# Local attention: turning the x of the tile two on in the middle of the tile instead of at its end

## The chip, the cores and the metric

The kernel runs on one core of a Trainium2 chip. The metric is the device time of one execution in microseconds (us), as the median of several runs. A core has five engines that run their own instruction streams in order and meet at semaphores: TensorE (PE, matrix products and transposes), VectorE (DVE), ScalarE (ACT), GpSimd (POOL) and SyncE (SP), which in this kernel issues nearly all the DMAs of the part in question.

## What is computed

The reference is a chain of four blocks over 4096 tokens of width 256: a long convolution, a mixture of experts, an attention over chunks, and a small transformer of two layers whose attention is local. The change touches the local attention of the last block, which is computed twice, once per layer. Cut to what matters:

```python
def _layer(x, wqkv, qs, ksc, wo, ...):
    h = shift_token(x)                    # second half of the columns comes from the token before
    q, k, v = split(h @ wqkv)             # 8 heads of 64
    q, k = rotary_xpos(l2norm(q) * qs, l2norm(k) * ksc)
    o = local_attention(q, k, v)          # windows of 128: each sees itself and the one before, masked softmax
    x = x + o @ wo
    ...                                   # then a gated feed-forward
```

## The kernel before

`window_attention` walks through 32 tiles of 128 tokens (one window each), two tiles per pass of a loop (`tile_pairs`): the first two and the last two tiles are written out, the rest runs in a hardware loop on each engine. The index `u` is the parity of the tile and picks one of two buffers (`x[u]`, `hT[u]`, `rot[u]` and so on). The order of work on each engine is written by hand in a function `tile`, and waits on counted semaphores tie the engines together; `wait(pe, pT_sb, t, p)` waits until the count of tile t has reached p.

On PE, tile t runs: the first half of its scores (`scores(t, 0)`, L622), the projection of k of the next tile (`project(t + 1, .., 1)`, L582), the second half of the scores, the turning of the first pair of probabilities (`pT_pair`, L635), the projection of q of the next tile, the second pair, the output projection of the tile before (L662), the third and fourth pair, the projection of v of the next tile (L590), the turning of the inverse sums (`turn_inv`, L657), the turning of q and k of the next tile (L601, L609), the product with v (L648), and last `turn_x(t + 2)`: two transposes (L572, L573) of x and of the shifted x of the tile two on, into the second bank of `ps_T`. The same bank takes the turned q and every second pair of probabilities.

ACT copies the turned x to `hT[u]` (`turned_h`, L366), between the copy of the turned q (L378) and the copy of v (L383). Before these it runs the exps (L393), the squares of k and q (L372) and the copies of the turned probabilities (L400); `turned_inv` (L405) copies the inverse sums. DVE masks the scores pair by pair (L502, bias in L508), scales the output of the tile before (L520), rotates and normalises k and q of the next tile (L456 to L485), takes the reciprocal of the sums (L514), adds the residual (L526) and copies the turned k (L492).

SP's stream is a single queue. Its step for tile t is, in this order: `reload(t, u)` waits for `hT_ps` and `rot_ready` of tile t and then issues three loads for tile t + 2, x (L251), x_shift (L252) and the rotary table rot (L253), which all count on `x_loaded[u]`; `write_inverse(t, u)` waits for `inv_sb` of tile t, ACT's copy of the inverse sums, and writes them to memory (L290); `store(t - 1)` (L260), `load_res(t + 1)` (L256); `spread` waits until the inverse sums are written and reads them back widened (L297, two DMAs). Steps 1 to 28 run in a loop of two steps. `turn_x` waits for the three loads of its tile, and for two copies that empty the bank it writes.

Of the kernel before, what the change touches and what calls it, by code (L numbers as in the profile page):

```python
# [18 lines left out]
TILES = TOKENS // P  # L19
# [24 lines left out]
def wait(engine, count, tile, k=None):  # L44
    engine.wait_ge(count.sem, count.at(tile, k))
# [88 lines left out]
def tile_pairs(engine, pairs, body):  # L134

    for u in (0, 1):  # L140
        body(u, u, 0, True)
    with engine.Fori(1, pairs - 1) as i:
        for u in (0, 1):
            body(i * 2 + u, u, i, True)
    for u in (0, 1):
        body(2 * (pairs - 1) + u, u, pairs - 1, u == 0)


def first(tile):

    return isinstance(tile, int) and tile == 0
# [16 lines left out]
def window_attention(s, banks, ident, w_qkv, w_o, weights_in, rotary, mask_dram, inv_rows):  # L168
# [43 lines left out]
    def at_layer(layer, s, before, x_in, x_out, qk_scale, prefetch):  # L212
# [9 lines left out]
        hT_ps, hT_sb, qk_ps, v_ps, v_sb = c("hT_ps"), c("hT_sb"), c("qk_ps", 2), c("v_ps"), c("v_sb")  # L222
# [3 lines left out]
        qT_ps, kT_ps, qT_sb, kT_sb = c("qT_ps"), c("kT_ps"), c("qT_sb"), c("kT_sb")  # L226
        s_ps, s_masked, bias_done = c("s_ps", 2), c("s_masked", HEADS), c("bias_done", PAIRS)
        exp_done, pT_ps, pT_sb, pv_done = c("exp_done", HEADS), c("pT_ps", PAIRS), c("pT_sb", PAIRS), c("pv_done")
# [3 lines left out]
        def turn(a):  # L232

            return 2 - a

        def before_last(t):
            return isinstance(t, int) and t == TILES - 2

# [120 lines left out]
        def scalar(act):  # L359
            for q in (hT_sb, v_sb, squared, qT_sb, exp_done, pT_sb, inv_sb):  # L360
                q.prime(act)

            def turned_h(t, u):
                wait(act, hT_ps, t)
                wait(act, v_ps, t - 2)
                act.copy(hT[u][:, :, :], ps_T[:, 1, 0:KT, :]).then_inc(hT_sb.sem, 1)  # L366

            def square(t, a):

                wait(act, normed2, t - 1, turn(a))  # L370
                wait(act, qk_ps, t, turn(a))
                act.activation(squares[:, a, :], ps_qk[:, a, :], ACT.Square, scale=(0.125, 1.0)[a])\  # L372
                    .then_inc(squared.sem, 1)

            def turned_q(t):
                wait(act, qT_ps, t)
                wait(act, s_ps, t - 1)
                act.copy(qT[:, :, :], ps_T[:, 1, :, :]).then_inc(qT_sb.sem, 1)  # L378

            def keep_v(t, u):  # L380
                wait(act, v_ps, t)
                wait(act, pv_done, t - 1)
                act.copy(v[:, u, :], ps_v[:, :]).then_inc(v_sb.sem, 1)  # L383

            def exps(t, u, p):
                wait(act, bias_done, t, p + 1)
                if p < 2:
                    wait(act, pT_ps, t - 1, p + 3)
                else:
                    wait(act, pT_ps, t, p - 1)  # L390
                for j in (0, 1):
                    h = 2 * p + j
                    act.activation(probs[:, p % 2, j, :], masked[:, p % 2, j, :], ACT.Exp,  # L393
                                   bias=bias[:, p, j:j + 1], scale=inv_norm[u][:, 0, h:h + 1],
                                   accum_out=total[u][:, h:h + 1]).then_inc(exp_done.sem, 1)

            def pT_copy(t, p):
                wait(act, pT_ps, t, p + 1)
                wait(act, pv_done, t - 1)
                act.copy(pT[:, p, :, :], ps_T[:, p % 2, :, :]).then_inc(pT_sb.sem, 1)  # L400

            def turned_inv(t, u):
                wait(act, inv_ps, t)
                wait(act, oT_done, t - 2)
                act.copy(inv_turned[u][:, :], ps_qk[0:HEADS, 0, 0:P]).then_inc(inv_sb.sem, 1)  # L405

            act.wait_ge(consts_set, memsets)
            turned_h(0, 0)
            for a in (1, 0):
                square(0, a)  # L410
            yield
            turned_q(0)
            turned_h(1, 1)
            keep_v(0, 0)
            yield

            def tile(t, u, i, more):
                exps(t, u, 0)
                exps(t, u, 1)
                if more:  # L420
                    square(t + 1, 1)
                pT_copy(t, 0)
                exps(t, u, 2)
                if more:
                    square(t + 1, 0)
                pT_copy(t, 1)
                exps(t, u, 3)
                pT_copy(t, 2)
                pT_copy(t, 3)
                turned_inv(t, u)  # L430
                if more:
                    turned_q(t + 1)
                if more and not before_last(t):
                    turned_h(t + 2, u)
                if more:
                    keep_v(t + 1, 1 - u)

            tile_pairs(act, TILES // 2, tile)
            yield

# [122 lines left out]
        def tensor(pe):  # L563
# [3 lines left out]
            def turn_x(t, u, i):  # L567

                pe.wait_ge(x_loaded[u], (i + 1) * 3 * DMA)
                wait(pe, qT_sb, t - 1)  # L570
                wait(pe, pT_sb, t - 2)
                pe.transpose(ps_T[:, 1, 0, :], x[u][:, 0:P], ident[:, :])  # L572
                pe.transpose(ps_T[:, 1, 1, :], x_shift[u][:, :], ident[:, :]).then_inc(hT_ps.sem, 1)  # L573

            def project(t, u, a):
                wait(pe, hT_sb, t)
                wait(pe, squared, t - 1, turn(a))
                wait(pe, sin_done, t - 1, turn(a))
                if a == 0:
                    wait(pe, inv_sb, t - 2)  # L580
                for k in range(KT):
                    mm = pe.matmul(ps_qk[:, a, :], hT[u][:, k, :], w_qkv[:, k, a * INNER:(a + 1) * INNER],  # L582
                                   start=(k == 0), stop=(k == KT - 1))
                mm.then_inc(qk_ps.sem, 1)
# [28 lines left out]
            def scores(t, b):  # L613

                if b == 0:
                    wait(pe, s_masked, t - 1)
                else:
                    wait(pe, s_masked, t, 4)
                for p in (2 * b, 2 * b + 1):
                    for j in (0, 1):  # L620
                        half = slice(j * HEAD_DIM, (j + 1) * HEAD_DIM)
                        mm = pe.matmul(ps_s[:, j, p % 2, :], qT[half, p, :],  # L622
                                       kT[half, p, :, :].rearrange("d a k -> d (a k)"), start=True, stop=True)
                mm.then_inc(s_ps.sem, 1)

            def pT_pair(t, p, more):
                wait(pe, exp_done, t, 2 * p + 2)
                if p == 0:
                    wait(pe, kT_sb, t)
                elif p == 1:  # L630
                    wait(pe, hT_sb, t + 1 if more else t)
                else:
                    wait(pe, pT_sb, t, p - 1)
                for n in range(4):
                    mm = pe.transpose(ps_T[:, p % 2, n, :], probs[:, p % 2, n // 2, (n % 2) * P:(n % 2 + 1) * P],  # L635
                                      ident[:, :])
                mm.then_inc(pT_ps.sem, 1)
# [21 lines left out]
            def project_out(t):  # L659
                wait(pe, oT_done, t)  # L660
                for n in range(PAIRS):
                    mm = pe.matmul(ps_y, oT[:, n, :], w_o[:, n, :], start=(n == 0), stop=(n == PAIRS - 1))  # L662
                mm.then_inc(y_ps.sem, 1)

            pe.wait_ge(consts_set, memsets)
            if before:
                before.read(pe, 1)
            turn_x(0, 0, 0)
            pe.wait_ge(weights_in, 2 * (layer + 1) * DMA)
            if before:  # L670
# [16 lines left out]
            def tile(t, u, i, more):  # L687
                wait(pe, qT_sb, t)
                wait(pe, kT_sb, t)
                scores(t, 0)  # L690
                if more:
                    project(t + 1, 1 - u, 1)
                scores(t, 1)
                pT_pair(t, 0, more)
                if more:
                    project(t + 1, 1 - u, 0)
                pT_pair(t, 1, more)
                if not first(t):
                    project_out(t - 1)
                pT_pair(t, 2, more)  # L700
                pT_pair(t, 3, more)
                if more:
                    project_v(t + 1, 1 - u)
                turn_inv(t, u)
                if more:
                    turn_q(t + 1)
                    turn_k(t + 1)
                values(t)
                if more and not before_last(t):
                    turn_x(t + 2, u, i + 1)  # L710

            tile_pairs(pe, TILES // 2, tile)
            yield
# [2202 lines left out]
```

## Time and profile before

| | |
|---|---|
| time, median of 3 runs | 2964.24 us (2964.08 to 2966.76) |
| the profiled execution | 2976.5 us, its span 2974.6 us |
| TensorE clock granted, mean of the span | 0.949 |
| PE busy | 2650.1 us, 89% of the span |
| DVE busy | 1575.6 us, 53% |
| ACT busy | 1148.5 us, 39% |
| local attention alone, layer 0 | about 1500 to 1910 us of the span |
| local attention alone, layer 1 | about 2270 to 2676 us of the span |

The page gives busy times of whole engines; the timeline of one engine gives start, duration and, in brackets, the idle time ahead of an instruction and what released it. Consecutive instructions of one line are merged into one row, whose last column is their number. A PE row's end is modelled, and rows of pipelined matmuls overlap. An SP row is the issue of a DMA; how long after that the data has landed is told for each line of code.

### The profile page before, as it was taken

The numbers are of one execution on the slowest core, as the hardware profiler recorded it, in microseconds if no ns is written. First come the engines' busy times: TensorE is split into PE (matmuls) and PEld (weight loads), VectorE is DVE, ScalarE is ACT, GpSimd is POOL, SyncE is SP. The second block draws the span as 40 slices with busy tenths as digits, with TensorE's granted clock in tenths as the row PEclk, the third lists the DMA queues.
The fourth block names the chain that finished last, engine by engine and source line by source line (L and its number), as shares of the span: only waits on it lengthen the run. The fifth ranks groups of instructions, "written<-read, shape, count | busy, mean of one in ns | idle before, by whom it ended". The sixth has DMA issues, their size and how long they took to land. (4 is left out here: it accounts for less than half of the span.)

```text
span 2974.6 us, 61037 instructions
## 1 busy us (share of the span) xinstructions
PE 2650.1 (89%) x20086; PEld 1931.0 (65%) x20087; DVE 1575.6 (53%) x4483; ACT 1148.5 (39%) x2676; POOL 549.3 (18%) x545
## 2 busy tenths in 40 slices
PE   3886677599999983999799999989989999998998
PEld 1456677599999982788566666656546666665565
DVE  4774443511111115899677777732327777774443
ACT  1660012022222222566466666621126666663111
POOL 0000021022222220111222222211112222221121
PEclk9998986599999996999899999999989999999999
DMA  2007745155555546222221111121111111111211
GB/s 61 29 14 224 207 148 174 51 186 182 178 178 187 180 130 226 61 68 70 86 58 58 58 58 58 51 75 42 46 61 55 58 57 56 55 57 53 68 57 39
DMA packets 237090, 279.59 MB, mean 94 GB/s; under 512 B 21850, under 2 KB 211123, under 8 KB 236854
## 3 DMA queue, kind: packets, MB, share of 16 engines
q1 hardware_dynamic: 213164, 240.35, 25.8%
q10 hardware_dynamic: 16906, 18.88, 2.1%
q0 software_dynamic: 6912, 18.88, 2.0%
q8 instruction: 72, 1.18, 0.2%
q14 instruction: 36, 0.29, 0.0%
HBM read 237.37 MB, written 40.67 MB: 93 GB/s over the span
## 5 line engine op out<-in xcount | busy, mean ns | idle before, releaser
L393 ACT ACTIVATE win_probs<-win_masked,win_bias,win_inv_norm 128x256 f32<-128x256 f32 x512 | 303.2, 595 | 105.7 <-DVE win_bias L508 105.7
L347 POOL TENSOR_TENSOR win_inv_norm<-win_norm,win_minus_half 128x8 f32<-128x8 f32 x128 | 210.3, 1643 | 707.7 <-DVE win_norm L479 707.7
L1069 PE MATMUL last_ps<-ffn_hT,last_w_up 128*128 128x512 f32 (+1 forms) x704 | 305.1, 593 | 0.0
L2592 PEld LDWEIGHTS expert_ps_h<-expert_xT,first_high 128*128 128x128 f32 x2304 | 270.7, 193 | 5.5 <-issue 1.9
L2592 PE MATMUL expert_ps_h<-expert_xT,first_high 128*128 128x128 f32 x2304 | 271.3, 276 | 1.3 <-DVE expert_xT L2556 0.7
L2611 PE MATMUL expert_ps_y<-first_low,expert_hT 128*128 x1152 | 260.4, 379 | 0.0
L502 DVE CUSTOM_DVE_ANT_0 win_masked<-last_ps,win_mask 128x256 f32<-128x256 f32 x512 | 196.3, 421 | 113.1 <-issue 92.4
L582 PE MATMUL last_ps<-last_w_qkv,win_hT 128*128 128x512 f32 x512 | 253.8, 620 | 1.2 <-issue 1.2
L1069 PEld LDWEIGHTS last_ps<-ffn_hT,last_w_up 128*128 128x128 f32 (+1 forms) x704 | 132.9, 189 | 162.8 <-issue 161.8
L2611 PEld LDWEIGHTS expert_ps_y<-first_low,expert_hT 128*128 128x128 f32 x1152 | 213.3, 190 | 26.1
L2544 ACT ACTIVATE expert_hT<-expert_ps_h 128x512 f32<-128x512 f32 x144 | 86.0, 598 | 283.6 <-PE expert_ps_h L2592 283.6
L1053 PE MATMUL last_ps<-last_w_down,ffn_hidden 128*128 128x256 f32 x768 | 174.4, 381 | 5.5 <-DVE ffn_hidden L1001 5.5
L635 PEld LDWEIGHTS last_ps<-last_ident,win_probs 128*128 128x128 f32 x1024 | 118.7, 142 | 80.4 <-issue 66.5
L1053 PEld LDWEIGHTS last_ps<-last_w_down,ffn_hidden 128*128 128x128 f32 x768 | 143.7, 190 | 36.6 <-DVE ffn_hidden L1001 11.1
L2556 DVE COPY expert_xT<-expert_ps_x 128x256 f32<-128x256 f32 x72 | 30.6, 425 | 255.4 <-PE expert_ps_x L2581 255.4
L635 PE MATMUL last_ps<-last_ident,win_probs 128*128 128x128 f32 x1024 | 161.0, 281 | 5.2 <-ACT win_probs L393 3.4
L929 ACT ACTIVATE ffn_act_g<-last_ps,ffn_bias_up 128x512 f32<-128x512 f32 x80 | 55.0, 687 | 284.7 <-PE last_ps L1069 284.7
L1001 DVE SCALAR_TENSOR_TENSOR ffn_hidden<-last_ps,ffn_bias_up,ffn_act_g 128x512 f32<-128x512 f32 x96 | 71.8, 748 | 169.6 <-ACT ffn_act_g L929 169.6
L622 PE MATMUL last_ps<-win_kT,win_qT 64*128 64x256 f32 x1024 | 147.1, 406 | 11.0 <-DVE win_top L502 10.6
L400 ACT COPY win_pT<-last_ps 128x512 f32<-128x512 f32 x256 | 147.9, 578 | 18.3 <-PE last_ps L635 9.7
L582 PEld LDWEIGHTS last_ps<-last_w_qkv,win_hT 128*128 128x128 f32 x512 | 89.6, 195 | 88.7 <-issue 88.7
L2567 DVE COPY expert_y<-expert_ps_y 128x256 f32<-128x256 f32 x72 | 30.6, 425 | 217.8 <-PE expert_ps_y L2611 217.8
(264 smaller groups left out, 4732.0 us busy)
## 6 DMA issues: line engine op xcount, KB each, us to landing
first_high<-expert_up SPq DMA_DIRECT2D x72, 1024.0 KB, 5.0
first_low<-taps_by_start SPq DMA_DIRECT2D x32, 576.0 KB, 5.0
first_low<-taps_by_start ACTq DMA_DIRECT2D x32, 576.0 KB, 4.8
win_inv_wide<-inv_rows SPq DMA_DIRECT2D x128, 128.0 KB, 3.0
first_low<-expert_down SPq DMA_DIRECT2D x8, 1024.0 KB
first_low<-out_rows SPq DMA_DIRECT2D x16, 512.0 KB, 8.8
win_rot<-rotary SPq DMA_DIRECT2D x64, 128.0 KB, 2.2
inner<-win_y SPq DMA_DIRECT2D x64, 128.0 KB, 1.7
```

The source lines that it names most:

```text
L347: pool.tensor_tensor(inv_norm[u][:, a, :], norm2[:, a, :], minus_half[:, :], ALU.pow)\
L393: act.activation(probs[:, p % 2, j, :], masked[:, p % 2, j, :], ACT.Exp, bias=bias[:, p, j:j + 1], scale=inv_norm[u][:, 0, h:h + 1], accum ...
L400: act.copy(pT[:, p, :, :], ps_T[:, p % 2, :, :]).then_inc(pT_sb.sem, 1)
L502: dve.tensor_tensor_reduce(out=masked[:, p % 2, j, :], in0=ps_s[:, j, p % 2, :], in1=mask[:, which, :, :].rearrange("p a k -> p (a k)"), s ...
L582: mm = pe.matmul(ps_qk[:, a, :], hT[u][:, k, :], w_qkv[:, k, a * INNER:(a + 1) * INNER], start=(k == 0), stop=(k == KT - 1))
L622: mm = pe.matmul(ps_s[:, j, p % 2, :], qT[half, p, :], kT[half, p, :, :].rearrange("d a k -> d (a k)"), start=True, stop=True)
L635: mm = pe.transpose(ps_T[:, p % 2, n, :], probs[:, p % 2, n // 2, (n % 2) * P:(n % 2 + 1) * P], ident[:, :])
L1053: mm = pe.matmul(ps_y[b][:, (n % 2) * DIM:(n % 2 + 1) * DIM], hidden[:, f, n * P:(n + 1) * P], w_down[:, f, :], start=(f == 0), stop=(f == ...
L1069: mm = pe.matmul(bank[0:m, f % 2, :], w_up[:, k, cols:cols + m], hT[:, k, :], start=(k == 0), stop=(k == KT - 1))
L2544: act.activation(hT[u][:, 4 * n:4 * n + 4, :], ps_h[:, u, n, :].rearrange("p (f t) -> p f t", f=4), ACT.Gelu)\
L2592: mm = pe.matmul(ps_h[:, u, n, f * P:(f + 1) * P], w_up[u][:, k, cols], xT[u][:, k, :], start=(k == 0), stop=(k == KT - 1))
L2611: mm = pe.matmul(ps_y[:, u, 0:DIM], hT[u][:, f, :], w_down[:, bass.ds((expert * FT + f) * DIM, DIM)], start=(f == 0), stop=(f == FT - 1))
```

## The change

`turn_x(t + 2)` on PE moves from the end of tile t to the place between the projection of k of tile t + 1 and the second half of the scores of tile t. `turned_h(t + 2)` on ACT moves from its place after the turned q to the place between the exps of the second pair and the squares of k. Three waits are fitted to the new order: `turn_x` now waits for the copies of the turned q of tile t and of the probabilities of tile t - 1, where it waited for the copies one tile later; the second pair of probabilities waits for the copy of the turned x of tile t + 2 (the last tile that there is, at the end). SP's, GpSimd's and DVE's streams are unchanged.

```diff
+        def last_turned(t):
+            return min(t + 2, TILES - 1) if isinstance(t, int) else t + 2
+
@@ scalar: tile
                 exps(t, u, 0)
                 exps(t, u, 1)
+                if more and not before_last(t):
+                    turned_h(t + 2, u)
                 if more:
                     square(t + 1, 1)
...
                     turned_q(t + 1)
-                if more and not before_last(t):
-                    turned_h(t + 2, u)
                 if more:
                     keep_v(t + 1, 1 - u)
@@ tensor: turn_x
                 pe.wait_ge(x_loaded[u], (i + 1) * 3 * DMA)
-                wait(pe, qT_sb, t - 1)
-                wait(pe, pT_sb, t - 2)
+                wait(pe, qT_sb, t - 2)
+                wait(pe, pT_sb, t - 3)
@@ tensor: pT_pair
                 elif p == 1:
-                    wait(pe, hT_sb, t + 1 if more else t)
+                    wait(pe, hT_sb, last_turned(t))
@@ tensor: tile
                 scores(t, 0)
                 if more:
                     project(t + 1, 1 - u, 1)
+                if more and not before_last(t):
+                    turn_x(t + 2, u, i + 1)
                 scores(t, 1)
...
                 values(t)
-                if more and not before_last(t):
-                    turn_x(t + 2, u, i + 1)
```

## Rows read from the trace of the kernel before

**Rows 1.** The page, part 1: busy time and share of each engine.

```profile
PE 2650.1 (89%) x20086; PEld 1931.0 (65%) x20087; DVE 1575.6 (53%) x4483; ACT 1148.5 (39%) x2676; POOL 549.3 (18%) x545
```

**Rows 2.** Table by stage: us, then busy PE, PEld, DVE, ACT, POOL, clock, DMA.

```profile
1500.00:1910.00 410.00, 404.13 (x2584) 257.84 (x2582) 315.19 (x1063) 262.47 (x713) 106.95 (x81) 1.00 0.19 56
```

**Rows 3.** Timeline of PE, one even and one odd tile: start, us, instruction.

```profile
1641.75 0.27 PE L657 MATMUL last_ps<-last_ident,win_inv_total 128*8 128x128 f32 x1
...
1644.78 0.33 PE L572 MATMUL last_ps<-last_ident,win_x 128*128 128x128 f32 x1
...
1645.15 1.14 PE L622 MATMUL last_ps<-win_kT,win_qT 64*128 64x256 f32 x8
1646.21 1.98 PE L582 MATMUL last_ps<-last_w_qkv,win_hT 128*128 128x512 f32 x4
1648.44 1.14 PE L622 MATMUL last_ps<-win_kT,win_qT 64*128 64x256 f32 x8 [0.24 <-DVE win_top L502]
...
1657.00 0.27 PE L657 MATMUL last_ps<-last_ident,win_inv_total 128*8 128x128 f32 x1
...
1660.04 0.33 PE L572 MATMUL last_ps<-last_ident,win_x 128*128 128x128 f32 x1
...
1661.47 1.98 PE L582 MATMUL last_ps<-last_w_qkv,win_hT 128*128 128x512 f32 x4
1663.38 1.13 PE L622 MATMUL last_ps<-win_kT,win_qT 64*128 64x256 f32 x8
...
1671.83 0.27 PE L657 MATMUL last_ps<-last_ident,win_inv_total 128*8 128x128 f32 x1
```

**Rows 4.** Timeline of DVE in the even tile: first mask of the second half, reciprocal.

```profile
1649.63 0.42 DVE L502 CUSTOM_DVE_ANT_0 win_masked<-last_ps,win_mask 128x256 f32<-128x256 f32 x1 [0.32 <-ACT win_probs L393]
...
1656.67 0.19 DVE L514 RECIPROCAL win_inv_total<-win_total 128x8 f32<-128x8 f32 x1
```

**Rows 5.** Timeline of SP in the same two tiles: the last of three loads.

```profile
1646.66 0.33 SPq L253 DMA_DIRECT2D win_rot<-rotary  x1
...
1662.32 0.33 SPq L253 DMA_DIRECT2D win_rot<-rotary  x1
```

**Rows 6.** Waits of SP, 1500 to 1910: us in total, times, longest.

```profile
SPq L45 <- ACT win_inv_turned L405: 273.7, 27, 10.8
```

**Rows 7.** L253, 1500 to 1910: issue to landing; timelines, head of layer 1.

```profile
DMA to landing us min/median/max: 2.1/2.2/2.7
...
2206.73 0.43 SPq L253 DMA_DIRECT2D win_rot<-rotary  x1
...
2208.96 0.45 PE L572 MATMUL last_ps<-last_ident,win_x 128*128 128x128 f32 x1 [8.55 <-DMA win_rot<-rotary]
```

**Rows 8.** Timeline of ACT, even tile: copy of hT, last exp ahead of squares.

```profile
1645.26 0.37 ACT L366 COPY win_hT<-last_ps 128x256 f32<-128x256 f32 x1 [2.12 <-PE last_ps L573]
...
1649.47 0.59 ACT L393 ACTIVATE win_probs<-win_masked,win_bias,win_inv_norm 128x256 f32<-128x256 f32 x1
```

**Rows 9.** Layer 0, tile 0: load of tile 2, landing, second scores.

```profile
1467.07 0.44 SPq L253 DMA_DIRECT2D win_rot<-rotary  x1
...
DMA to landing us min/median/max: 5.2/5.2/5.2
...
1467.68 1.13 PE L622 MATMUL last_ps<-win_kT,win_qT 64*128 64x256 f32 x8
```

**Rows 10.** Table by stage, as in rows 2, at the head of layer 1.

```profile
2216.00:2220.00 4.00, 2.06 (x7) 0.76 (x6) 3.78 (x8) 0.60 (x1) 1.65 (x1) 1.00 1.03 339
...
2222.00:2226.00 4.00, 3.60 (x13) 1.95 (x12) 1.69 (x9) 2.18 (x4) 1.32 (x2) 0.50 0.02 4
...
2230.00:2234.00 4.00, 2.82 (x15) 1.57 (x12) 3.84 (x15) 3.72 (x10) 0.00 (x0) 1.00 0.00 0
```

**Rows 11.** Timeline of PE at the head of layer 1.

```profile
2224.85 3.72 PE L582 MATMUL last_ps<-last_w_qkv,win_hT 128*128 128x512 f32 x4
...
2234.34 0.66 PE L635 MATMUL last_ps<-last_ident,win_probs 128*128 128x128 f32 x4 [1.52 <-ACT win_probs L393]
```

## Prediction

> **What bounds the kernel now.** I read the page first, for where the time lies: TensorE (PE) is busy 89% of the span [rows 1]. Then the table by stage, for the stretch of layer 0 in which the window attention runs alone: PE is busy for 404.13 of 410.00 us, at a granted clock of 1.00 [rows 2]; layer 1 runs the same tiles, and I take its tiles as those of layer 0. So the stage is filled by PE, but a busy PE does not tell which wait ends last. For that I read the PE timeline of two consecutive tiles [rows 3]. An even tile t (its second scores 1648.44) and an odd one (1663.38) repeat all through: turn_inv, L657, stands at 1641.75, 1657.00 and 1671.83, so the tiles take 15.25 and 14.83 us, 30.08 us a pair. Third, the VectorE (DVE) timeline: from the first mask of the second half (L502 at 1649.63, 0.05 us after the second scores end, 1648.44 + 1.14) DVE works to the reciprocal (L514 at 1656.67, ends 1656.86), and turn_inv starts at 1657.00 [rows 3, 4]. So from the second scores to turn_inv, 8.56 us in the even tile and 8.45 in the odd one, DVE's work is as long as PE's, and nothing in it can slide. What delays the second scores delays the tile.
>
> Fourth, the SyncE (SP) timeline. The load of x of tile t+2 belongs to step t, and SP reaches it only after turn_inv of tile t-1: inverse written (L290), y stored, residual loaded, inverse spread, and then x, x_shift and rot (L251 to L253). L253 is issued at 1646.66 and 1662.32 [rows 5], that is 4.91 us after turn_inv for the even tile and 5.32 us for the odd one (the next pass of SP's loop begins there). The wait table names one wait of SP in this stretch, 27 times, 273.7 us in all: the inverse that ScalarE copies (L405) [rows 6]. A rot load lands 2.2 us after its issue (2.1 to 2.7); at the head of layer 1, where PE waits for just this load, L572 starts 2.23 us after L253 is issued (2206.73 to 2208.96) [rows 7]. So today x of tile t+2 is there at 1648.89 and is used at 1660.04: more than 11 us of room.
>
> **The change part by part.**
> (a) PE: turn_x(t+2) leaves the end of the tile. Its two transposes hold PE from 1644.78 to the start of the scores at 1645.15, 0.37 us [rows 3]. The first scores and the projection of k come 0.37 us earlier. That gains nothing if something behind them waits for another thing, see (c).
> (b) PE: turn_x(t+2) stands ahead of the second scores and costs its 0.37 us there. By itself (a) and (b) cancel, except in even tiles, where PE idles 0.24 us ahead of the second scores for DVE [rows 3]; that idle time could hide part of it (rival A).
> (c) The wait that moves with it. turn_x waits for all three loads of x_loaded. Even tile: x at 1646.66 + 2.23 = 1648.89, while the projection of k, 0.37 us earlier, ends at 1646.21 + 1.98 - 0.37 = 1647.82. PE idles 1.07 us, and the second scores start at 1648.89 + 0.37 = 1649.26 where they started at 1648.44: **+0.82 us**. Odd tile: x at 1662.32 + 2.23 = 1664.55, scores at 1664.92 against 1663.38: **+1.54 us**. Behind the waiting transpose stand, on PE, the second scores, the turning of the probabilities, the projections of q and v and turn_inv; DVE's masks and ScalarE's (ACT's) exps of the second half wait for those scores. And the load waits for turn_inv of the tile before, through ACT's copy and SP's queue: the late start is not made up in the next tile, it comes back in each. The new period is a ring: turn_inv to L253, landing, turn_x, second scores to turn_inv: 4.91 + 2.23 + 0.37 + 8.56 = 16.07 us and 5.32 + 2.23 + 0.37 + 8.45 = 16.37 us; 32.44 against 30.08 us a pair. The shortened end of the tile is not in this ring, so (a) gains nothing.
> (d) ACT: the copy of hT (L366, 0.37 us by its row) leaves the end, where ACT had nothing else to do for 2.12 us, and stands between the second exps and the squares [rows 8]. It needs the transposes, done 0.48 us after they start (1644.78 to 1645.26), so at 1649.37 in the even tile; the exps end at 1649.47 + 0.59 = 1650.06. Squares and pT_copy then start up to 0.37 us later than now, but pT_copy needs pT_pair 0, which follows the scores that are 0.82 to 1.54 us later. The copy lies under that delay: nothing. Without the delay it would cost up to 0.37 us a tile (rival B).
> (e) The other queues. SP's reload(t) waits for hT_ps(t), which now comes a good 10 us earlier; as SP is held by the inverse and not by this [rows 6], no DMA moves forward. GpSimd waits for the x_loaded of a tile loaded a whole tile before; nothing. The widened waits (qT_sb of t, pT_sb of t-1 in turn_x; hT_sb of t+2 in pT_pair 1) ask for things long done: nothing.
> (f) The ends. Tile 0 of layer 0: x of tile 2 is issued behind the weights of the next stage, at 1467.07, and lands 5.2 us later, 1472.27; the second scores, at 1467.68 now, would follow at 1472.27 + 0.06 + 0.37 = 1472.70 [rows 9]: +5.0 us, once. Tile 0 of layer 1 has its x in time: +0.37. Tile 30 has no turn_x ahead of it any more: -0.37 in each layer.
>
> **The sum.** Tiles 1 to 29 wait, in two layers: 58. Odd tiles 3 to 27 are 13 per layer, 26 x 1.54 = 40.0; the even ones (28) and tiles 1 and 29 of each layer, which SP reaches without its loop's branch and which I take like even ones (4), 32 x 0.82 = 26.2; ends 5.0 + 0.4 - 0.7 = 4.7. Together +70.9 us. The profiled execution took 2976.5 us for a span of 2974.6, 12.3 us over the median of the three runs; the tiles' rows hold for either, so I add to the median: 2964.24 + 70.9 = **3035.1 us** (and 3047 for a run like the profiled one). Bounds: the landing lies between 2.1 and 2.7 us in the rows, -0.1 to +0.5 us from what I took, -6 to +27 us over 58 tiles; I take the row where PE itself waited. From second scores to turn_inv, ACT gets some 0.3 us of room, of which PE could use the 0.1 us by which the two tiles differ: -6 us. The first tile's load may find the queue emptier: -5 us. Since the chain could also be a little longer than read, I keep 3005 to 3065.
>
> **A rule against the change, and the clock.** What the rows show: in layer 1's first tile PE stands still for 1.52 us before L635 at 2234.34, and the transposes after it take 0.66 us for four; the granted clock is 1.00 in that stretch. In 2222 to 2226, after a stretch in which PE worked for 2.06 of 4.00 us, it is 0.50, the lower of its two levels (1.2 GHz), and the four matmuls of a projection take 3.72 us, not 1.98 [rows 3, 10, 11]. The Trainium skill, "TensorE: Matmul & The Clock Gate", section "HAM oscillation — how this bites in real kernels", says that waits between bursts of matmuls can throttle the clock again and again; its Part 4 adds that transposes don't count as busy in the same way. By that rule, the idle 1.07 to 1.47 us that the change makes ahead of two transposes, once a tile, would slow the matmuls after it; the trace has a gap of this size without it. By the row the sum stays 3035 us; by the rule it is rival C's.
>
> **The rivals.**
> A, faster: x is there in time, because SP gets to reload earlier than I read. Then the even tiles hide 0.24 us of turn_x in the idle time ahead of the second scores: 28 x 0.24 = 6.7 us, 2957.5 us. It decides if x lands before the projection of k ends, 1647.82 in the even tile, so more than 1.07 us earlier than its row. For it: hT_ps is released earlier. Against it: the only wait of SP is the inverse [rows 6], and the loads keep their place behind it. 0.05.
> B, slower by less: x in time, but ACT's run of exps and copies is lengthened by 0.37 us in 60 tiles: +22, 2986 us. 0.04.
> C, clock: my forecast, and in half of the 58 tiles the second scores and the projection of q run at the lower level: 1.74 us more for the projection and, in the same ratio, 1.0 for the scores, 2.7 us: 29 x 2.7 = 78, so 3113 us. Against it: the gap of 1.52 us at full clock, and a PE that still works some 91% of the period. 0.07.
> D: the change does nothing (the transposes are carried out in another place than written, or the moved step hides fully), 2964 us. PE takes its matmuls in the written order in all rows. 0.02.
> The forecast has 0.82.
>
> **How the numbers follow.** 3035 us is the likeliest case's time; 3005 to 3065 takes in its bounds and leaves out A to D and a little of its own tails, under 2 in 10. A measurement of this kernel tells some 0.2% (6 us) from no change. A is faster by just over that: 0.05. D and an A or B of half size: 0.04. The rest, 0.91, is slower.
>
> **What would show it.** In the profile after: the PE timeline has an idle time of 1.0 to 1.5 us ahead of L572, put down to the DMA of rot (or x); turn_inv comes every 16.1 and 16.4 us; L253 still 4.9 to 5.3 us after turn_inv; from second scores to turn_inv still 8.4 to 8.6 us; ACT no longer waits 2.1 us for hT at the tile's end; granted clock 1.00. I am wrong if L253 is issued well earlier after turn_inv (A), if L572 follows the projection of k without a gap and ACT has none (B), or if the clock of 1500 to 1900 is well under 1.00 (C).

## The result: 2.7% slower, and the profile after

| | before | after |
|---|---|---|
| median | 2965.69 us (6 runs, 2964.08 to 2966.84) | 3046.56 us (6 runs, 3041.73 to 3051.7) |
| the profiled execution | 2976.5 us, span 2974.6 | 3051.7 us, span 3049.8 |
| granted clock, mean of the span | 0.949 | 0.948 |
| a pair of tiles (even + odd), mean of tiles 5 to 28 in both layers | 15.27 + 14.83 = 30.10 us | 16.23 + 16.22 = 32.45 us |

The ratio of after to before is 1.0274, with a 95% interval of [1.0261, 1.0288]; brackets behind a ratio mean this interval all through. The medians are 80.9 us apart. The two profiled spans are only 75.2 us apart, because the profiled run before lay 10.8 us over its median and the one after 5.1 us.

Line numbers of PE, SP, DVE and ACT are 3 higher after the change: `turn_x` is L575 and L576, the projection of k and q L585, the scores L625, `turn_inv` L660, the load of rot L256.

First the table by stage for 1500 to 1910 us, as in [rows 2] (us, busy PE, PEld, DVE, ACT, POOL with the number of instructions, granted clock, DMA share, GB/s):

```profile
1500.00:1910.00 410.00, 368.38 (x2388) 237.54 (x2389) 289.50 (x978) 245.52 (x658) 99.08 (x75) 1.00 0.18 53
```

PE is busy for 368.38 us of the same 410 in which it was busy for 404.13 [rows 2], and the other engines too do less per us. No engine has become the bound: all wait. The clock is at its upper level. The table of waits of the same stretch (engine, line, what was waited for: us in total, times, longest) says for what:

```profile
PE last_ps L575 <- DMA win_rot<-rotary: 34.7, 26, 2.0
...
SPq L45 <- ACT win_inv_turned L408: 283.5, 25, 11.7
```

PE's 34.7 us before L575 are new, one wait a tile. They make up nearly all of the 35.8 us of work that PE lost. SP's wait is the one of [rows 6], still the only one. The PE timeline of an odd and then an even tile, to be laid beside [rows 3]:

```profile
1641.21 0.27 PE L660 MATMUL last_ps<-last_ident,win_inv_total 128*8 128x128 f32 x1 [0.34 <-DVE win_inv_total L517]
...
1645.31 1.98 PE L585 MATMUL last_ps<-last_w_qkv,win_hT 128*128 128x512 f32 x4
1648.71 0.33 PE L575 MATMUL last_ps<-last_ident,win_x 128*128 128x128 f32 x1 [1.41 <-DMA win_rot<-rotary]
...
1649.07 1.13 PE L625 MATMUL last_ps<-win_kT,win_qT 64*128 64x256 f32 x8
...
1657.52 0.27 PE L660 MATMUL last_ps<-last_ident,win_inv_total 128*8 128x128 f32 x1 [0.23 <-DVE win_inv_total L517]
...
1661.62 1.98 PE L585 MATMUL last_ps<-last_w_qkv,win_hT 128*128 128x512 f32 x4
1664.78 0.32 PE L575 MATMUL last_ps<-last_ident,win_x 128*128 128x128 f32 x1 [1.18 <-DMA win_rot<-rotary]
...
1665.14 1.14 PE L625 MATMUL last_ps<-win_kT,win_qT 64*128 64x256 f32 x8
...
1673.70 0.27 PE L660 MATMUL last_ps<-last_ident,win_inv_total 128*8 128x128 f32 x1 [0.34 <-DVE win_inv_total L517]
```

The timeline of SP in the same two tiles has the loads that end these waits, as [rows 5] had them:

```profile
1646.55 0.33 SPq L256 DMA_DIRECT2D win_rot<-rotary  x1
...
1662.44 0.33 SPq L256 DMA_DIRECT2D win_rot<-rotary  x1
```

Read together: `turn_inv` at 1641.21, rot issued 5.34 us later, landed 2.16 us after that (PE starts at 1648.71), second scores at 1649.07, the next `turn_inv` 8.45 us later. That is 16.31 us around; the even tile takes 4.92 + 2.34 + 0.36 + 8.56 = 16.18 us. The gaps of 1.41 and 1.18 us stand ahead of L575, after the projection of k has ended.

The timeline of DVE, for [rows 4]:

```profile
1650.26 0.42 DVE L505 CUSTOM_DVE_ANT_0 win_masked<-last_ps,win_mask 128x256 f32<-128x256 f32 x1 [2.15 <-issue]
...
1657.18 0.20 DVE L517 RECIPROCAL win_inv_total<-win_total 128x8 f32<-128x8 f32 x1
```

From the first mask to the end of the reciprocal it takes 7.12 us (7.23 before), so DVE neither makes up the late start nor adds to it; it stands idle for 2.15 us ahead of the mask (0.32 before). ACT, for [rows 8]:

```profile
1649.18 0.37 ACT L369 COPY win_hT<-last_ps 128x256 f32<-128x256 f32 x1 [0.29 <-PE last_ps L576]
1649.45 0.60 ACT L375 ACTIVATE win_squares<-last_ps 128x512 f32<-128x512 f32 x1
...
1650.83 0.58 ACT L403 COPY win_pT<-last_ps 128x512 f32<-128x512 f32 x1 [0.78 <-PE last_ps L638]
```

Behind the moved copy ACT still waits 0.78 us for the turned probabilities. The copy costs nothing here.

Last the head, PE in tile 0 of layer 0, for [rows 9]:

```profile
1466.20 0.48 PE L575 MATMUL last_ps<-last_ident,win_x 128*128 128x128 f32 x1 [5.51 <-DMA win_rot<-rotary]
...
1466.82 2.08 PE L625 MATMUL last_ps<-win_kT,win_qT 64*128 64x256 f32 x8
1468.83 1.11 PE L638 MATMUL last_ps<-last_ident,win_probs 128*128 128x128 f32 x4
```

and the table by stage there, and at tile 1 of layer 1 (columns as above):

```profile
1466.00:1470.00 4.00, 3.80 (x15) 2.65 (x16) 1.01 (x8) 0.89 (x3) 0.00 (x0) 0.50 0.00 0
...
2282.00:2287.00 5.00, 5.00 (x18) 2.89 (x19) 3.10 (x14) 2.63 (x7) 0.00 (x0) 0.66 0.00 0
```

After a gap of 5.51 us the granted clock is at the lower level (0.50, that is 1.2 GHz), and the scores take 2.08 us, not 1.14. In tile 1 of layer 1, behind a gap of 1.81 us, it is 0.66 in the mean of 5 us.

Where the time went, from the starts of `turn_inv` and of the first scores in the two PE timelines (us):

| stretch | layer 0 | layer 1 | predicted |
|---|---|---|---|
| tile 0, first scores to `turn_inv` | 13.44 to 20.76: +7.3 | 13.78 to 14.30: +0.5 | +5.0; +0.4 |
| tile 1 | 15.24 to 16.71: +1.5 | 14.59 to 17.94: +3.4 | +0.8 each |
| tiles 2 to 29 | 421.46 to 455.90: +34.4 | 421.68 to 455.85: +34.2 | +32.3 each |
| tiles 30, 31 | 32.99 to 33.07: +0.1 | 36.44 to 34.99: -1.5 | -0.4 each |

Together +79.9 us, and so nearly all that the medians show. What made tiles 30 and 31 of layer 1 1.5 us shorter, I did not trace.

### The profile page after: what moved, and what is told of

Same layout as the page of the kernel before. It is cut to its first block and busy times, and to the rows that moved or that the text cites. A ratio compares the mean times of both kernels' runs of the same rounds, so it can differ in the third digit from the quotient of the medians.

```text
span 3049.8 us, 61037 instructions
## 1 busy us (share of the span) xinstructions
PE 2645.6 (87%) x20086; PEld 1933.9 (63%) x20087; DVE 1575.5 (52%) x4483; ACT 1156.8 (38%) x2676; POOL 549.4 (18%) x545
## 3 DMA queue, kind: packets, MB, share of 16 engines
q8 instruction: 72, 1.18, 0.2%
## 5 line engine op out<-in xcount | busy, mean ns | idle before, releaser
L585 PE MATMUL last_ps<-last_w_qkv,win_hT 128*128 128x512 f32 x512 | 258.6, 630 | 1.2 <-issue 1.2
L638 PE MATMUL last_ps<-last_ident,win_probs 128*128 128x128 f32 x1024 | 150.8, 280 | 3.0 <-ACT win_probs L396 3.0
L625 PE MATMUL last_ps<-win_kT,win_qT 64*128 64x256 f32 x1024 | 147.4, 407 | 4.3 <-DVE win_top L505 3.7
L585 PEld LDWEIGHTS last_ps<-last_w_qkv,win_hT 128*128 128x128 f32 x512 | 91.5, 199 | 90.8 <-issue 90.8
```

What stands on the lines that cost most here:

```text
L625: mm = pe.matmul(ps_s[:, j, p % 2, :], qT[half, p, :], kT[half, p, :, :].rearrange("d a k -> d (a k)"), start=True, stop=True)
```

## The experiments

My theory: the loss is the wait for a load that SP issues too late for the new place, and nothing else in the change costs anything. The rivals: the place itself (PE's second scores behind the transposes, ACT's longer run) costs; or the clock does. Each kernel's ratio is to the kernel before, run beside it. From one series of runs to the next the kernel before itself moved by up to 4.7 us (2965.69 to 2970.43), so a difference between medians of two series holds to some 5 us. The added lines shift the line numbers again: the first transpose of `turn_x` is L575 to L578, the scores are L625 to L628.

### The loads one step earlier, in both kernels

SP's step t issues the loads of tile t + 3 into the other buffer, ahead of everything else in the step, and a first one stands before the loop. The order on PE and ACT stays that of each kernel.

```diff
-            def step(t, u, pair):
-                reload(t, u)
+            def step(t, u, pair, more=True):
+                if more:
+                    reload(t + 1, 1 - u)
...
+            reload(1, 1)
             write_inverse(0, 0)
```

After the change:

> The changed kernel with the loads of x, x_shift and rot issued one step earlier (step t loads for tile t+3, where it loaded for t+2); PE, ACT, DVE and GpSimd keep their streams. Late load: L572 no longer waits for the DMA, the cost of 81 us goes away, the place itself costs nothing, 2957 to 2968 us. Place (the two transposes and the copy in the middle of the tile lengthen PE or ACT by themselves): between 2980 and 3046 us without a DMA wait. Clock: half-clock spells remain without the waits, over 2970 us.

On the kernel before:

> The kernel before with the same earlier loads and nothing else. Late load: x had more than 11 us of room, so no change, 2962 to 2969 us. If the loads themselves were better placed there (queue, contention), it would be faster or slower by as much as the first experiment differs from the kernel before.

Measured: 2961.85 us after, 0.9973 [0.9963, 0.9984]; 2969.43 us before, 1.0006 [0.9993, 1.0019]. The earlier loads are worth nothing clear of noise to the old order and 85 us (3046.56 - 2961.85) to the new. PE's timeline, an even tile and then an odd one:

```profile
1649.22 1.98 PE L587 MATMUL last_ps<-last_w_qkv,win_hT 128*128 128x512 f32 x4
1651.04 0.27 PE L577 MATMUL last_ps<-last_ident,win_x 128*128 128x128 f32 x1
...
1651.45 1.14 PE L627 MATMUL last_ps<-win_kT,win_qT 64*128 64x256 f32 x8
...
1664.11 1.99 PE L587 MATMUL last_ps<-last_w_qkv,win_hT 128*128 128x512 f32 x4
1665.93 0.27 PE L577 MATMUL last_ps<-last_ident,win_x 128*128 128x128 f32 x1
...
1666.24 1.14 PE L627 MATMUL last_ps<-win_kT,win_qT 64*128 64x256 f32 x8
```

There is no gap ahead of L577 in any of the tiles 1 to 29, and a pair takes 29.57 us, less than the 30.10 before. So the place is no cost but a gain. From the projection of k to the second scores it is 2.23 us in the even tile, as without the transposes (1646.21 to 1648.44 in [rows 3]): there they lie wholly in the wait for DVE. In the odd tile it is 2.13 against 1.91 us. Tiles 5 to 28 agree: the even tiles are 0.37 us shorter than before, the odd ones 0.16. In tiles 1 to 29 of both layers that makes 15.3 us. The medians show only 6 us of it, as tile 0 of layer 0, whose load still waits behind the weights, takes 21.19 us here and 13.44 before.

The Trainium skill, "DMA: Bandwidth & Descriptors", section "Rules for kernel authors", advises to issue a DMA early and wait on its semaphore late. The runs agree: the change moved only the wait, earlier by most of a tile, and lost 81 us; with the issue moved too it gained 6 (2967.92 - 2961.85).

### Less of the wait: rot on its own semaphore

`turn_x` needs x and x_shift, but waits for rot as well, which SP issues after them. Here only GpSimd waits for rot.

```diff
-  sp.dma_start(rot[u][:, :, :], ...).then_inc(x_loaded[u], DMA)
+  sp.dma_start(rot[u][:, :, :], ...).then_inc(rot_loaded[u], DMA)
...
-                pool.wait_ge(x_loaded[u], (i + 1) * 3 * DMA)
+                pool.wait_ge(rot_loaded[u], (i + 1) * DMA)
...
-                pe.wait_ge(x_loaded[u], (i + 1) * 3 * DMA)
+                pe.wait_ge(x_loaded[u], (i + 1) * 2 * DMA)
```

> The changed kernel with rot on a semaphore of its own, for which only GpSimd waits; turn_x then waits for x and x_shift, issued 0.5 us before rot and landing in 2.0 us where rot takes 2.1 to 2.2. Late load: L572 starts 0.6 to 0.8 us earlier in 58 tiles, 35 to 46 us less than 3046, so 3000 to 3012 us. Place or clock: within 10 us of 3046 us.

Measured: 3005.87 us, 1.0124 [1.0102, 1.0145]. Of 58 gaps ahead of `turn_x` the mean is 0.71 us, where after the change it is 1.32. Two of them in PE's timeline:

```profile
1654.73 0.32 PE L576 MATMUL last_ps<-last_ident,win_x 128*128 128x128 f32 x1 [0.60 <-DMA win_x_shift<-stage]
...
1670.80 0.33 PE L576 MATMUL last_ps<-last_ident,win_x 128*128 128x128 f32 x1 [1.06 <-DMA win_x_shift<-stage]
```

The releaser is now x_shift. 58 x 0.61 = 35 us of the 40.7 that were won are the shorter gaps. So rot is the last of the three, as read, and half of the loss was for data that `turn_x` doesn't use.

### More of the wait: SP held ahead of its loads

48 increments of an otherwise unused semaphore stand ahead of the loads in each step, in both kernels.

```diff
             def step(t, u, pair):
+                for _ in range(48):
+                    sp.sem_inc(held, 1)
                 reload(t, u)
```

After the change:

> The changed kernel with SP held by 48 semaphore increments ahead of each load of x (tiles 1 to 29 of each layer), some 1 to 3 us as read from the trace. Late load: the time rises by 58 times that delay, 60 to 170 us over 3046 us. Place: no change, 3046 us. Clock: longer waits at the same place let the clock fall in more tiles, and the rise is more than 58 times the delay.

On the kernel before:

> The kernel before with SP held by the same 48 increments ahead of each load, 2.9 us a tile as the trace of the changed kernel with them shows. Late load: x has 11 us of room there, so nothing, within 5 us of 2968. If holding SP costs by itself (its later writes and spreads), it is slower here too, by up to 58 x 2.9 = 168 us.

Measured: 3290.93 us after, 1.1094 [1.1071, 1.1117]; 2967.67 us before, 0.9996 [0.9987, 1.0005]. The hold puts off the issue of rot by 2.8 us in even tiles and 3.0 in odd ones (in layer 0, 7.76 and 8.34 us after `turn_inv`, where it was 4.92 and 5.32). The old order has that room: its rot is issued at 1659.26 and used at 1668.79, lines of SP's and PE's timelines:

```profile
1659.26 0.33 SPq L254 DMA_DIRECT2D win_rot<-rotary  x1
```

```profile
1668.79 0.33 PE L575 MATMUL last_ps<-last_ident,win_x 128*128 128x128 f32 x1
```

The new order pays for it, in each tile: 58 x 2.92 = 170 us. But it lost 244.4 us against the change as it stands. The rest is the clock. PE's timeline in one tile, and the table by stage around it:

```profile
1643.87 1.98 PE L588 MATMUL last_ps<-last_w_qkv,win_hT 128*128 128x512 f32 x4
1650.38 0.48 PE L578 MATMUL last_ps<-last_ident,win_x 128*128 128x128 f32 x1 [4.53 <-DMA win_rot<-rotary]
...
1650.99 2.08 PE L628 MATMUL last_ps<-win_kT,win_qT 64*128 64x256 f32 x8
...
1653.91 2.32 PE L588 MATMUL last_ps<-last_w_qkv,win_hT 128*128 128x512 f32 x4
```

```profile
1643.00:1646.00 3.00, 2.85 (x12) 1.17 (x10) 1.89 (x13) 1.56 (x4) 0.00 (x0) 1.00 0.33 100
1650.00:1656.00 6.00, 5.62 (x18) 3.27 (x19) 2.69 (x14) 2.63 (x7) 0.00 (x0) 0.60 0.00 0
1656.00:1661.00 5.00, 5.00 (x27) 3.57 (x26) 4.75 (x10) 3.31 (x8) 1.64 (x1) 1.00 0.00 0
```

The granted clock is at the upper level before the gap, lower for some us behind it, and up again in the same tile. All 58 tiles show it, behind gaps of 3.81 to 6.18 us. From the second scores to `turn_inv` an even tile takes 9.69 us and an odd one 9.93, in the mean 1.3 us more than before: 58 x 1.3 = 76 us, and 170 + 76 = 246 us.

### Tile 0 of layer 0: its load ahead of the weights

```diff
             yield
+            reload(0, 0)
             if prefetch:
                 prefetch(sp)
-            reload(0, 0)
```

On the change:

> The changed kernel with the load for tile 2 issued ahead of the next stage's weights, where it stood behind them. The wait of 5.5 us in tile 0 of layer 0 goes, and with it the matmuls at half clock right after it (some 2 us): 3046 - 7 = 3039 us. If the half clock there has another cause than the wait: 3041 us. If tile 1's own wait takes over what tile 0 loses: 3046 us.

On the change with the earlier loads:

> The changed kernel with both: loads one step earlier and the load for tile 2 ahead of the weights. The first alone gave 2962 us and kept the wait in tile 0 (4.5 us and half clock after it). Late load: 2962 - 7 = 2955 us, 13 us faster than the kernel before. Place: no better than 2960 us.

Measured: 3035.89 us, 1.0224 [1.0208, 1.024], and 2955.5 us, 0.9952 [0.9935, 0.9969]. That is 10.7 us and 6.4 us less than without it. PE's timeline in tile 0 of the former:

```profile
1458.56 3.53 PE L585 MATMUL last_ps<-last_w_qkv,win_hT 128*128 128x512 f32 x4
1461.93 0.27 PE L575 MATMUL last_ps<-last_ident,win_x 128*128 128x128 f32 x1
...
1462.24 1.14 PE L625 MATMUL last_ps<-win_kT,win_qT 64*128 64x256 f32 x8
```

There is no gap, and the scores take 1.14 us: tile 0 is down from 20.76 to 13.80 us (before the change: 13.44). With the earlier loads alone it still took 21.19 us, now 13.01. So the weights ahead in the queue cost the first tile 7 to 8 us, of which the clock behind the gap is a part. Of the 10.7 us the first tile makes up 7.0; in the profiled execution the clock falls in none of the 58 tiles (1 to 29 in both layers), where after the change it fell in two, at 2.6 us together. Of the 8.2 us with the earlier loads, 1.3 come back in tile 1 (14.41 to 15.73).

### The turning behind the second scores

Here `turn_x` follows `scores(t, 1)`, so the scores that DVE and ACT need don't queue behind the load.

```diff
                     project(t + 1, 1 - u, 1)
+                scores(t, 1)
                 if more and not before_last(t):
                     turn_x(t + 2, u, i + 1)
-                scores(t, 1)
                 pT_pair(t, 0, more)
```

On the change, its loads untouched:

> The changed kernel with its loads as they are, and turn_x moved on by one step, behind the second scores and ahead of the first turning of probabilities. Late load: the second scores and DVE's masks no longer stand behind the wait; x lands at about the end of the second scores, so what is left is 0 (even) to 0.5 us (odd) of wait and 0.37 us of transposes on a PE that is as full as DVE: 2965 to 3000 us. If the cost lay in what ACT does in the middle of the tile, or in the transposes as such, it stays near 3046 us.

On the change with the earlier loads and the load of tile 0 ahead of the weights:

> Both load changes (one step earlier, and ahead of the weights in tile 0), and turn_x behind the second scores, where nothing of DVE waits for it. With x always there, place alone is compared: ahead of the second scores gave 2955 us and a pair of tiles of 29.57 us. If the transposes hide best behind the scores, a pair falls to 29.4 us and the time to 2945 to 2952 us; if PE is the longer path from the second scores to turn_inv, as the kernel with the late load and this place suggests (8.6 to 9.0 us there, 8.4 to 8.6 us else), they cost what they hide, 2953 to 2962 us.

Measured: 2965.95 us, 0.9984 [0.9972, 0.9996], and **2944.13 us, 0.9919 [0.9906, 0.9933]**, the fastest kernel of all. With the late loads, PE's timeline has in an even and an odd tile:

```profile
1647.68 0.33 PE L575 MATMUL last_ps<-last_ident,win_x 128*128 128x128 f32 x1
...
1662.72 0.33 PE L575 MATMUL last_ps<-last_ident,win_x 128*128 128x128 f32 x1 [0.39 <-DMA win_rot<-rotary]
```

The load is as late as in the change, but the second scores of 1.14 us run meanwhile: of 58 gaps 27 are left, of 0.33 us in the mean, and a pair takes 29.76 us. With the earlier loads too there is none:

```profile
1649.44 1.14 PE L627 MATMUL last_ps<-win_kT,win_qT 64*128 64x256 f32 x8
1650.51 0.33 PE L577 MATMUL last_ps<-last_ident,win_x 128*128 128x128 f32 x1
...
1650.79 0.60 PE L640 MATMUL last_ps<-last_ident,win_probs 128*128 128x128 f32 x4
...
1657.97 0.27 PE L662 MATMUL last_ps<-last_ident,win_inv_total 128*8 128x128 f32 x1
```

From the second scores to `turn_inv` it is 8.59 us in even and 8.52 us in odd tiles, 0.02 and 0.08 more than before, although two transposes of 0.37 us now stand in between. So DVE's chain of masks and sums covers them almost wholly, and the pair falls to 29.38 us. The two layers' stages from the first `turn_inv` to the last are 6 us shorter than with the transposes ahead of the scores; the other 5 us of the difference between the two medians (2955.5 - 2944.13 = 11.4) lie outside these stages and were not traced.

## Why the prediction was right in its mechanism and short by 10 us

**(c), the wait that moves with the step: right, and the bulk.** The forecast of +70.9 us was made of 58 late tiles (66.2) and the ends (4.7), and the pair came out at 32.45 us for 32.44. PE waits ahead of `turn_x` for rot, the scores and all behind them start late, and the ring (`turn_inv`, inverse to memory, load, `turn_x`, scores, `turn_inv`) brings the delay back in each tile. The two runs with less and with more of the wait show that it goes one to one into the tile (in the held kernel the clock comes on top), and the controls on the kernel before that the load's time matters only in the new place. By tile it was less exact. From `turn_inv` to the issue of rot it was taken as 4.91 us in even and 5.32 in odd tiles, and from there to `turn_x` as 2.23 in both; in tiles 5 to 28 it is 4.97 and 5.26, then 2.34 and 2.15. So the even tiles lose 0.96 us (predicted 0.82) and the odd ones 1.39 (1.54); that the two errors cancel in the pair is luck.

**(f), the ends: the term that was mis-sized most.** "+5.0 us, once" for tile 0 of layer 0 measured +7.3. The gap was read about right: the second scores come 5.56 us later after the first ones. The rest is 1.76 us more from the second scores to `turn_inv` (9.88 for 8.12 us), at the lower clock. (The 7.3 is rather too small: the first scores of this tile took 2.08 us before and 1.13 after, so the profiled execution before began the tile at the lower clock.) The step took the delay of a load for its whole cost and left out what PE does after 5.51 us of standing still, though the table by stage at the head of layer 1 already had a stretch at 0.50 [rows 10]. Likewise tile 1, which I "take like even ones" at 0.82: +1.5 and +3.4 us, where the gaps were 2.20 and 1.81 us; 1.5 of the 3.4 us are the clock, see rival C. In layer 1 rot took 3.24 us from its issue (2278.73) to `turn_x` (2281.97), a landing over the 2.1 to 2.7 of [rows 7], and in SP's timeline the issue alone took 1.33 us, not 0.33:

```profile
2278.73 1.33 SPq L256 DMA_DIRECT2D win_rot<-rotary  x1
```

**(a) and (b), the place: mis-sized, and hidden by (c).** I let the two cancel in the sum, and only rival A counted 0.24 us in even tiles. With the load in time the place saves 0.53 us a pair, 0.37 in even and 0.16 in odd tiles. The price was taken from the idle time in brackets in one row. The distance from the start of the projection of k to that of the second scores tells more: 2.23 us in the even and 1.91 in the odd tile [rows 3], so 0.32 us of room. For the odd tiles no row of before showed any.

**(d) and (e): right.** ACT's copy lies under its wait for the probabilities, and no DMA moved forward: SP waits for the inverse as before.

**Rival A** had the place's gain right in sign, but not its condition: the loads did not come forward by themselves. When they are brought forward, the gain is there. That its 6.7 us come so near to the 6.1 measured is luck: the tiles give 15.3 us, and tile 0 of layer 0 takes 7.8 back. **Rival B** is out: with x in time, ACT's copy does not lengthen the tile. **Rival C** was put as all or nothing, "in half of the 58 tiles" at 2.7 us. It happened in 2 of 58, tiles 1 and 4 of layer 1, and cost there 1.5 and 1.1 us from the second scores to `turn_inv`; the held kernel has it in all 58. The price was too high because only a part of what I had put at the lower clock ran there: the scores take 1.40 and the projection of q 2.84 us in tile 1 of layer 1, not twice their time:

```profile
2281.97 0.33 PE L575 MATMUL last_ps<-last_ident,win_x 128*128 128x128 f32 x1 [1.81 <-DMA win_rot<-rotary]
...
2284.57 2.84 PE L585 MATMUL last_ps<-last_w_qkv,win_hT 128*128 128x512 f32 x4
```

The 9.0 us by which the sum fell short of the rows' 79.9 are: 2.3 in tile 0 of layer 0; 3.2 in tile 1 of both layers; 4.0 in tiles 2 to 29 of both, of which 3.6 stand in tiles 2 to 4, the second spell of the clock (1.1) and gaps of up to 2.00 us among them; and -0.5 in the last tiles and tile 0 of layer 1.

## What to carry to other kernels

An instruction that is moved forward takes its waits with it: look up when the data of its last load is issued, not only whether there is room today, and move the load along, or place the wait where nothing on the critical chain queues behind it. Where the load itself waits for the end of the tile before, the lateness doesn't wear off: add up the ring, and multiply by the number of tiles. An idle gap of the bounding engine that another engine sets is free room; it is read from the distance between the starts of two rows, and it pays only for work whose inputs are there by then.

## What the hardware did unexpectedly

Gaps of PE once a tile, of 0.86 to 2.20 us in the kernel after, left the granted clock at the upper level in 56 of 58 tiles, and it came down in two, behind gaps of 1.81 and 1.79 us; the longest gap, 2.20 us, was not among these. With the load of tile 0 ahead of the weights, it came down in none of the 58, behind gaps of up to 1.90 us. So the length of the gap alone doesn't tell it in this range, and what does stays open. With gaps of 3.81 to 6.18 us it came down in all 58 tiles, and the price was only 1.3 us a tile. By the Trainium skill, "TensorE: Matmul & The Clock Gate", section "HAM oscillation — how this bites in real kernels", waits between bursts of matmuls can throttle the clock again and again; the kernel described there waits some 3 to 5 us each time. The held kernel, with gaps about as long, agrees, 58 times of 58. The prediction let this bear on gaps of 1.07 to 1.47 us, and behind the short gaps of the change the clock came down 2 times of 58. That the transposes which follow the gap would by themselves bring the clock down is not borne out, as they follow it in all 58 tiles.
